# Cosine attention: square roots and key scalings at other places in the orders of ScalarE and VectorE

**Profiler page.** One profiled execution on the slowest core, in us unless ns is written; L12 is line 12 of the kernel. 1 busy time (PEld: TensorE's weight loads), 2 busy tenths in 40 slices (PEclk: granted clock), 3 DMA queues, 4 the chain that ended last, 5 costly groups with the idle time before them and its releaser, 6 DMA issues. The chain is left out here.

```text
span 2087.9 us, 32595 instructions
## 1 busy us (share of the span) xinstructions
PE 1718.5 (82%) x12058; PEld 1229.9 (59%) x12058; DVE 1137.2 (54%) x2175; ACT 793.2 (38%) x1847; POOL 405.2 (19%) x404
## 2 busy tenths in 40 slices
PE   1999999998585929995999999996886796499977
PEld 0455555555363616664888888885665474266654
DVE  3655455553664254665666666665675223555552
ACT  1244443344271315663333343333663121254440
POOL 0432223320101012000222223221110101222210
PEclk8999999999795968996999999997997798799985
DMA  3200000000501110000111111112331401200000
GB/s 117 84 9 8 8 8 1 1 1 1 188 2 41 46 55 30 24 9 22 59 42 41 40 40 40 45 36 73 111 106 65 149 26 33 67 16 16 9 10 18
DMA packets 68286, 88.57 MB, mean 42 GB/s; under 512 B 9650, under 2 KB 58620, under 8 KB 68096
## 3 DMA queue, kind: packets, MB, share of 16 engines
q1 hardware_dynamic: 66624, 83.20, 12.7%
q0 software_dynamic: 1536, 3.67, 0.6%
HBM read 80.43 MB, written 10.09 MB: 43 GB/s over the span
## 5 line engine op out<-in xcount | busy, mean ns | idle before, releaser
L1030 DVE TENSOR_REDUCE a_nmax<-ps 112x2 f32<-112x750 f32 x192 | 171.3, 934 | 114.0 <-PE ps L864 71.9
L951 ACT ACTIVATE a_probs<-ps,a_nmax 112x375 f32<-112x375 f32 x384 | 189.2, 590 | 11.8 <-DVE a_nmax L1030 11.8
L881 PEld LDWEIGHTS ps<-ident,a_probs 112*125 112x125 f32 x1152 | 145.6, 190 | 65.9 <-issue 45.4
L1583 PE MATMUL ps<-e_x_high,e_w_high 128*114 128x448 f32 (+1 forms) x432 | 160.6, 372 | 23.9 <-DVE e_down_low L1708 14.1
L881 PE MATMUL ps<-ident,a_probs 112*125 112x112 f32 x1152 | 173.1, 287 | 1.1 <-ACT a_probs L951 1.1
L1584 PE MATMUL ps<-e_x_low,e_w_high 128*114 128x448 f32 (+1 forms) x432 | 159.1, 368 | 0.0
L1585 PE MATMUL ps<-e_x_high,e_w_low 128*114 128x448 f32 (+1 forms) x432 | 159.1, 368 | 0.0
L222 PE MATMUL ps<-ident,xn 112*128 112x112 f32 x144 | 29.2, 397 | 152.5 <-DVE xn L182 141.0
L1642 ACT ACTIVATE e_sig<-ps 114x448 f32<-114x448 f32 (+1 forms) x108 | 58.6, 543 | 216.7 <-PE ps L1585 216.7
L1575 POOL TENSOR_TENSOR e_w_low<-e_w_loaded,e_w_high 128x682 fp32r<-128x682 f32 x34 | 62.4, 1860 | 361.3 <-ACT e_w_high L1624 361.3
L958 ACT ACTIVATE a_probsT<-ps 125x336 f32<-125x336 f32 x192 | 76.3, 448 | 137.9 <-PE ps L881 137.9
(11 more groups left out here) (363 smaller groups left out, 3651.5 us busy)
## 6 DMA issues: line engine op xcount, KB each, us to landing
e_w<-in_L_ffn_W SPq DMA_DIRECT2D x16, 1024.0 KB, 9.9
e_w_loaded<-in_L_ffn_W SPq DMA_DIRECT2D x36, 341.0 KB
e_w<-in_L_ffn_w SPq DMA_DIRECT2D x16, 512.0 KB, 8.0
a_cT<-in_ctxT SPq DMA_DIRECT2D x16, 375.0 KB, 3.0
e_down_loaded<-in_L_ffn_W SPq DMA_DIRECT2D x18, 228.0 KB
sorted_x<-in_zeros SPq DMA_DIRECT2D x2, 1792.0 KB, 12.8
e_x_tile<-sorted_x SPq DMA_DIRECT2D x14, 256.0 KB, 2.8
sorted_y<-e_o_tile SPq DMA_DIRECT2D x28, 128.0 KB, 1.7
```

The costliest lines, as they stand in the source:

```text
L881: last = nc.tensor.transpose(ps[0:KT, TURN[at % 2], t * TQ:(t + 1) * TQ], probs[:, at % 8, t * KT:(t + 1) * KT], ident[0:TQ, 0:TQ])
L951: nc.scalar.activation(probs[:, (4 * i + j) % 8, :], ps[0:TQ, j, 0:CK], ACT.Exp, bias=nmax[:, i % 8, j:j + 1]).then_inc(exped, 1)
L1030: nc.vector.tensor_reduce(nmax[:, i % 8, 2 * pair:2 * pair + 2], ps[0:TQ, 2 * pair:2 * pair + 2, 0:CK], AX.X, ALU.max, negate=True).then_i ...
L1583: nc.tensor.matmul(out, left[0], right[0], start=start, stop=False)
```

**Old kernel.**

| | us |
|---|---|
| time, median of 3 runs (lowest, highest) | 2088.53 (2085.89, 2093.02) |
| the profiled execution: its time, its span | 2090.05, 2087.9 |
| first and last maxima of this attention, start | 85.1, 502.0 |
| TensorE busy of the 57 us from 281 to 338 | 52.63 |
| VectorE, ScalarE, GpSimd busy in the same stretch | 31.09, 24.16, 16.72 |
| root (L483), reciprocal (L573), median of one | 0.258, 0.576 |
| table load at the root | 1.283 |
| scaling of one key tile (L582), shortest, median, longest | 1.208, 1.225, 2.926 |
| multiplying of R1 (L616) at 345.21 us | 0.62 |
| TensorE's wait for turned copies, 85 to 510 us: of ScalarE, of VectorE | 16.4 (26 times), 11.7 (7 times) |

**Reference program.**

```python
def l2_normalize(x):
    n = jnp.sqrt(jnp.sum(x * x, axis=-1, keepdims=True))
    return x / jnp.maximum(n, NORM_EPS)
...
q, k, v = (split_heads(q), split_heads(k), split_heads(v))
k = jnp.concatenate([k, nk], axis=2)
v = jnp.concatenate([v, nv], axis=2)
q = l2_normalize(q) * q_scale
k = l2_normalize(k) * k_scale
scores = jnp.einsum('bhid,bhkd->bhik', q, k) * SCALE
attn = jax.nn.softmax(scores, axis=-1)
out = jnp.einsum('bhik,bhkd->bhid', attn, v)
```

**Modification.** The root of the next batch moves from ahead of v0's copy to the end of the third step on ScalarE. On VectorE the last two sums of squares and the floor stay ahead of the turned copies of the third step, the reciprocal and the first key scaling move behind them and ahead of R1, the second scaling moves to the fourth step behind the maxima, and the third scaling to the place between the copies of a0 and a1. For the first batch the same work stands around k5 and v0.

```diff
--- before.py
+++ after.py
@@ -494,8 +494,6 @@
                     last = nc.scalar.activation(cT[:, i, :], bank[:, 0:CK], ACT.Identity, scale=ctx_gain[:, i:i + 1], bias=ctx_offset[:, i:i + 1])
                 elif name[0] == "v":
                     t, half = divmod(i, 2)
-                    if i == 0:
-                        square_roots(n + 1)
                     if i == 0 and n >= 2:
                         act.wait_ge(heads_ready, 4 * (n - 1))
                     last = nc.scalar.activation(v[p][0:KT, t, half * BANK:(half + 1) * BANK], bank[0:KT, :], ACT.Copy)
@@ -528,6 +526,8 @@
                 nc.scalar.activation(heads_raw[:, f, :], ps[:, OUT, 0:4 * TQ], ACT.Copy).then_inc(heads_copied, 1)
 
             for name in first:
+                if name == "v0":
+                    square_roots(1)
                 piece(name, 0)
             for i in range(STEPS):
                 todo = pieces(i)
@@ -543,6 +543,8 @@
                         piece(name, n)
                 for name, n in todo[4:]:
                     piece(name, n)
+                if i % G == 2 and i // G + 1 < B:
+                    square_roots(i // G + 2)
 
         @block.vector
         def _(dve):
@@ -577,27 +579,21 @@
                 dve.wait_ge(sq_ready, 8 * n + j + 1)
                 v_.tensor_reduce(ss[0:rows, at:at + 8], sq[0:rows, j % 4, :].rearrange("p (h d) -> p h d", d=HD), AX.X, ALU.add).then_inc(summed, 1)
 
+            def last_totals(n):
+                total(n, 6)
+                total(n, 7)
+                dve.wait_ge(summed, 8 * n + 8)
+                v_.tensor_scalar(floored[:, 0:4 * H], ss[:], 1e-24, None, ALU.max).then_inc(floor_ready, 1)
+
             def scale_keys(n, t):
+                dve.wait_ge(norm_ready, n + 2)
                 rows = k_tok[:, t, :].rearrange("p (h d) -> p h d", d=HD)
                 v_.tensor_tensor(rows, rows, bcast(inv_norm[:, (t + 1) * H:(t + 2) * H], 2, HD), ALU.mult).then_inc(k_scaled, 1)
 
             def piece(name, n):
                 p, at = n % 2, number[name, n]
                 bank, i = ps[:, PIECE[at % 2], :], int(name[1])
-                if name[0] == "v":
-                    if i == 0:
-                        total(n, 6)
-                        total(n, 7)
-                        dve.wait_ge(summed, 8 * n + 8)
-                        v_.tensor_scalar(floored[:, 0:4 * H], ss[:], 1e-24, None, ALU.max).then_inc(floor_ready, 1)
-                    if i == 1:
-                        inverse_norms(n + 1)
-                        dve.wait_ge(norm_ready, n + 2)
-                        scale_keys(n, 0)
-                    if i in (1, 2):
-                        scale_keys(n, i)
-                    return
-                if name[0] in "ct":
+                if name[0] in "cvt":
                     return
                 dve.wait_ge(piece_ready, at + 1)
                 if name[0] in "qk":
@@ -636,6 +632,11 @@
                 piece(name, 0)
                 if name == "q1":
                     context(1)
+                if name == "k5":
+                    last_totals(0)
+                    inverse_norms(1)
+                    for t in range(3):
+                        scale_keys(0, t)
             for i in range(STEPS):
                 todo = pieces(i)
                 if i < GROUPS_ALL:
@@ -643,18 +644,27 @@
                         dve.wait_ge(scored, 2 * i + pair + 1)
                         v_.tensor_reduce(nmax[:, i % 8, 2 * pair:2 * pair + 2], ps[0:TQ, 2 * pair:2 * pair + 2, 0:NK], AX.X, ALU.max,
                                          negate=True).then_inc(max_ready, 1)
+                n = i // G + 1
                 if i >= G and i % G == 0:
                     inverse(i // G - 1)
+                if n < B and i % G == 2:
+                    last_totals(n)
+                if n < B and i % G == 3:
+                    scale_keys(n, 1)
                 if i % G == 1 and i // G + 2 < B:
                     context(i // G + 2)
                 for j in range(4):
                     if 1 <= i <= GROUPS_ALL and j >= 2:
                         copy_turned(i - 1, j)
-                    for name, n in todo[j:j + 1]:
-                        piece(name, n)
-                for name, n in todo[4:]:
-                    piece(name, n)
-
+                    for name, m in todo[j:j + 1]:
+                        piece(name, m)
+                if n < B and i % G == 2:
+                    inverse_norms(n + 1)
+                    scale_keys(n, 0)
+                if n < B and i % G == 3:
+                    scale_keys(n, 2)
+                for name, m in todo[4:]:
+                    piece(name, m)
 
 def cross16(nc, core, tag, kind, A, x, gate, xnT, before, prefetch=None):
```

**Outcome.** Slower: a run takes 0.88% more time than it did.

The changed kernel took 2109.14 us (median of 6 runs, 2101.36 to 2113.25), the kernel before beside it 2090.88 us (6 runs, 2085.89 to 2094.07): ratio 1.0088, 95% interval 1.0064 to 1.0111, 18 us slower. On a second chip it was 2105.76 us (8 runs) against 2093.78 (17 runs), ratio 1.0058, interval 1.0035 to 1.0081.

What follows compares the result with a forecast made beforehand. TensorE was taken to set the pace: 3.4 us saved per batch, more given back, net 1.1 to 2.65 us lost in six batches, 1 to 3 gained in the first; 11 us taken onto 2088.5 gives 2099 us, range 2083 to 2108.

Steps and rivals of the forecast that it cites:

- the term for v4: Values piece v4, waiting for R1 to be read from its bank: starts about 11.6 us after the third turn, 1.45 us later than before.
- Both waits go, 3.4 us per batch: In the step that roots the norms, TensorE's waits of 1.50 and 1.90 us for turned copies both disappear.
- The first scaling pays the 1.7 us of overlap with GpSimd: VectorE's first key scaling, beside GpSimd's query scaling, is charged 1.7 us of overlap and ends at 10.7 us, before R1's multiply.
- The last scaling, between the query copies a0 and a1, costs 1.2 us: The turning of keys waits another 1.2 us, and ScalarE's chain of eight copies behind it starts as much later.
- The first batch gains 1 to 3 us: The first batch has no R1, so it was to gain 1 to 3 us while the six others lose.

**Why the prediction was wrong.**

The two new waits were seen where they are, but one of them was made too dear, and the cost that decides was no term of the sum. The time, 2109.1 us, lies above the range of 2083 to 2108; forecast were 11 us slower, measured 18. On a second chip it was 12 us slower. That this is near the 11, and that the direction held, is luck: with the term for v4 set right (below), the forecast's own terms, v4 1.0 us earlier and the keys 1.2 us later, come to about 1 us in the six batches, which is within 0.3% of before.

- **Main cause: TensorE's clock.** The change trades two short waits of TensorE per batch (1.50 and 1.90 us) for two others: 2.71 us before v4, a projection of values, which needs the bank that VectorE's multiply of R1 frees, and 1.43 us before the keys are turned. In a batch at full clock that costs 0.2 us (57.68 against 57.48). But behind the longer standing still TensorE's granted clock often falls to half: v4 then took 3.2 to 3.8 us instead of 1.98, the turning of keys 5.1 to 5.3 instead of 4.4, and such batches 60.5 to 61.4 us. With TensorE kept busy by transposes that nothing needs in both halts, and the other engines' work left where it was, the kernel went from 2105.76 to 2088.58 us on the same chip and all six middle batches to 57.67 us. So the low clock, not the waits, is the 17 us. Of the 17.5 us between the first trace of the change and that of before, 1.2 are waits, 10.7 slow batches and 3.7 the end of the stage (from the last reciprocal of the sums to the layer norm, 21.4 against 17.7 us), where the same matmuls ran at 0.68 of the clock instead of 0.86; 2 are spread over the rest.
- **No term for the clock.** This step failed: each wait was priced with its own length, and what TensorE does behind it at nothing, without a reason. The trace of before had the sign: in two of its six middle batches the 1.90 us wait was followed by 0.55 of the clock, and these were 1.63 us longer. By waits alone the change would have come out 1 to 3 us slower than before (0.2 us in each of six batches; 34.2 us of waits against 31.1 in all). This is worked out, not measured: the kernel before with its own halts filled was not run.
- **Both waits go, 3.4 us per batch.** Right, and a little more: counted from the start of the batch, the third turn came 3.8 us earlier.
- **The first scaling pays the 1.7 us of overlap with GpSimd, and v4 comes 1.45 us later.** This step failed too. The scaling took 1.22 us, and v4 started 9.5 us after the third turn, not 11.6. Counted from the start of the batch it came 1.0 us earlier than before (38.7 against 39.8 us). In the kernel before, the two scalings had taken 1.225 and 2.924 us: it was the second that paid, started 1.1 us into GpSimd's 2.94 us; it ended 1.1 us behind GpSimd's instruction, nearly the time of one scaling. The first starts 0.04 us ahead of GpSimd's and gets through. The Trainium skill, "SBUF — State Buffer", section "Who interferes with whom", says that a VectorE instruction with two inputs in SBUF contends with a GpSimd instruction that reads SBUF, and that the order of issue decides who is blocked; these durations agree with it.
- **The last scaling, between the query copies a0 and a1, costs 1.2 us.** Right: the wait before the keys rose from 0.20 to 1.43 us. With that scaling put ahead it was 0.20 us again.
- **The first batch gains 1 to 3 us.** It gained nothing in two of three traces of the change (from the first maxima to the first reciprocal of the sums 50.28 us against 50.30) and 1.1 us in the third. The late last scaling acts here too, and the step left it out: TensorE waits 2.4 us before the keys, and turns them at low clock in over 5 us. With both halts filled the first batch took 48.25 us, with the last scaling put ahead 47.2. Before, it held low clock of its own: one projection of values took 3.23 us instead of 1.9.
- The Trainium skill, "TensorE: Matmul & The Clock Gate", section "HAM oscillation — how this bites in real kernels", tells of a kernel whose every wait lets the clock fall so that the next matmuls run slow. In the slow batches this trace agrees: clock 1.00 up to the halt, 0.50 behind it. In the others the clock stayed at 1.00 behind the same halt.

What stays open: why four middle batches are slow behind the 2.7 us halt in two executions and one in a third, with the same waits. The end of the stage, whose code is the same, took 21.4 us in all three traces of the change, 17.7 before, and 16.2 at clock 1.00 with R1's multiply put ahead; the differences are low clock, but why it is low longer there in the changed kernel is open too.

**What to carry to other kernels.**

When a reordering turns several short waits of TensorE into fewer and longer ones, compare not their sum but what the granted clock does behind each; look for batches of two lengths in the trace. If in doubt fill the halt with transposes that nothing needs: if the time falls, the clock was the cost. Here the better order was to put the reader that frees a shared PSUM bank (R1's multiply) ahead of a chain that waits for another engine: 2070.9 us, against 2093.8 for the kernel before on the same chip.

**What the hardware showed.**

- A halt of TensorE of 2.7 us was followed by half clock in four, one and four of six batches in three executions with equal waits. Over 8 executions of the changed kernel on one chip the times spread from 2098.8 to 2114.0 us.
- What a halt costs hangs on the rest of the batch. The 1.42 us halt before the keys lowered no clock in the six middle batches where v4 had no halt; in four, where v4's halt was cut to 1.18 us by filling, it was followed by low clock (keys in 5.2 to 5.3 us instead of 4.4). Without the halt before the keys, half clock came behind the 2.7 us halt in all six batches, but each lost only 1.6 to 1.8 us (58.0 to 58.2 against 57.68 less the 1.23 us of wait), where the batches with half clock behind v4's halt and both halts in place lost 2.8 to 3.75. No run shows why.
- VectorE's multiply of R1, with one operand from PSUM, took 0.62 us beside GpSimd's query scaling; R0's, with GpSimd idle, took 0.62 too.
